# A Mamba-style decoder layer with routed experts: 48 identity products in place of 120 on TensorE, between the routing and the first expert slot

## The chip, the cores and the metric

The kernel runs on one core of one Trainium2 chip. The metric is the time of one execution on the device in microseconds; the median of three runs stands for a kernel. Times inside an execution count from the first instruction of the profiled one. PE is TensorE, DVE is VectorE, ACT is ScalarE, POOL is GpSimd and SP is SyncE, which here only issues transfers.

## What is computed

One pre-norm decoder layer over 32 tiles of 128 tokens with 256 features, in three parts, each added to its input:

```python
x = x + mamba(layernorm(x))              # in-proj, causal conv, silu, scan over tokens, gate, out-proj
x = x + cross_attention(layernorm(x), ctx)
x = x + moe(layernorm(x))                # 8 experts, top-1

# moe, for each token (x stands for its input):
assign = argmax(x @ centroids.T)         # the expert of the token
xhat = (x - mean) * rsqrt(var + 1e-5)
h = relu((xhat * ln_g[e] + ln_b[e]) @ w1[e].T + b1[e])    # 256 -> 1024
y = x + h @ w2[e].T + b2[e]                               # 1024 -> 256
out = a * y + (1 - a) * x                # a = sigmoid of the token's affinity to e
```

The change touches nothing of this. It lies between the second and the third part.

## The kernel before

The five engines each run one program written out by hand, and semaphores order them. PE's program has three parts. The first works through 8 groups of 4 tiles (projections, scan helpers). The second, `step_b`, again takes 8 groups through the attention and the affinities; its last piece is `prefix(G - 1)` (L773 and L776), which counts the tokens of each expert for the last group. The third runs 39 expert slots, each of 128 rows of tokens that share one expert.

Between the second and the third part other engines have work to do ahead of the first slot. POOL writes the token rows, sorted by expert, to memory (`rows_out`, L449). DVE turns the counts into tables: which expert a slot has, and where its rows begin (L1420 to L1449). SP waits for these tables and for all rows, and then issues the loads of the first four slots and of b2, in this order: rows of slot 0 (L342), `w1` of slot 1 (L336), rows 1, `w1` 2, rows 2, rows 3, b2 (L356), `w1` 3. The `w1` of slot 0 is issued earlier. Then SP waits for `d_h_done`, that is for slot 0 to be done with its buffer, before it issues the `w1` of slot 4.

POOL runs `normal(s)` for a slot when its rows are there: L494 makes `xhat` (the normalised rows) and signals `d_xhat`, L498 the scaled rows that are added at the end. `normal(2)` also waits for the transposes of slot 0, `normal(3)` for those of slot 1.

PE's program for the slots begins like this:

```python
keep_clock(KEEP)        # KEEP identity products, nobody reads them (L535)
xT(0, 0)                # waits for d_xhat; two transposes of xhat (L820)
keep_clock(4)
hidden(0, 0, 0)         # first product of slot 0 (L831); waits for w1 and for DVE's affine
xT(1, 1)
for s in range(PEEL):
    slot(s, s, 0)       # hidden(s+1), xT(s+2), y_part(s)
```

`keep_clock(n)` issues n products of the 128x128 identity with itself into PSUM bank 3; each f32 product is two passes in the profile, a weight load and a matmul record for each. It waits for no semaphore and signals none.

In a slot, DVE's `affine` (L1461) scales the transposed `xhat` into `xT_d`; `hidden` multiplies it by `w1` in 32 passes (L831); ACT (L1071, L1076) and DVE (L1469, L1475) apply the bias and relu and split the result into a high and a low part; `y_part` multiplies these by `w2` in 24 passes (L843 to L845), whose parts ACT (L1083) and DVE (L1481) make. DVE's program waits for the load of b2 once, ahead of its slot 0 and so ahead of `affine` for slot 2. The loads, the transposes and the products of later slots are issued ahead of their turn.

Of the kernel before, what the change touches and what calls it, by code (L numbers as in the profile page):

```python
# [32 lines left out]
def decoder_program(nc, x, ctx, ctx_t, in_w_t, dt_w_t, dt_b, out_w_t, wq_t, wk_t, wv, bv, lane_w,  # L33
# [24 lines left out]
    with ExitStack() as stack:  # L58
# [213 lines left out]

        ROW_SIGNS = 16
        PEEL = 4
        KEEP = 120
        LOOP = SLOTS // RING * RING

        block = stack.enter_context(nc.Block())
# [250 lines left out]
        def _(pe):  # L529
            matmul = nc.tensor.matmul  # L530

            def keep_clock(n):

                for _ in range(n):
                    matmul(bank[3][:, 0:P], ident[:, :], ident[:, :], start=True, stop=True)  # L535
# [281 lines left out]
            def xT(s, k):  # L817
                pe.wait_ge(S["d_xhat"], s + 1)
                for d in range(KD):
                    mm = nc.tensor.transpose(bank[0][:, d * P:(d + 1) * P], xhat_d[:, k % 2, d * P:(d + 1) * P], ident[:, :])  # L820
                mm.then_inc(S["d_xT_done"], 1)
# [32 lines left out]

            keep_clock(KEEP)
            xT(0, 0)
# [724 lines left out]
```

## Time and profile before

| | |
|---|---|
| median of three runs | 663.46 us (662.87 to 665.72) |
| the profiled execution | 662.92 us |
| its span, first to last instruction | 661.1 us |
| PE busy | 607.4 us, 92% of the span |
| DVE, ACT, POOL busy | 530.2, 401.7, 297.7 us |
| mean granted clock of TensorE | 0.953 |
| all identity products (L535) | 272 passes, 34.6 us |

The 1.8 us between the profiled execution and its span lie outside the instructions. A granted clock of 1.00 is 2.4 GHz, 0.50 is 1.2 GHz. Busy times of PE count the products that nobody reads as well. Where a row ends in brackets, it gives the idle time of that engine just ahead of the instruction and what ended it.

### The profile page before, as it was taken

How to read it: one execution, taken by the hardware profiler on the slowest of the kernel's cores; microseconds unless marked ns; L12 is line 12 of the kernel's file. 1: busy time of each engine (PE TensorE's matmuls, PEld its weight loads, DVE VectorE, ACT ScalarE, POOL GpSimd, SP SyncE). 2: the span in 40 equal slices, each digit the busy share in tenths (PEclk: the TensorE clock that was granted, in tenths of full speed). 3: DMA queues.
4: the chain of work that ended last, by engine and by line, in shares of the span. 5: the costliest groups of instructions: out<-in, count | busy, mean ns of one | idle time of the engine just before them, and what ended most of it. 6: DMA issues, size and time to landing. Idle time of an engine off the chain costs nothing.

```text
span 661.1 us, 14007 instructions
## 1 busy us (share of the span) xinstructions
PE 607.4 (92%) x4178; PEld 547.4 (83%) x4178; DVE 530.2 (80%) x1251; ACT 401.7 (61%) x824; POOL 297.7 (45%) x276
## 2 busy tenths in 40 slices
PE   4969899899999769999999999999999999999992
PEld 4656676677776648998998999999999999999992
DVE  3779999999989585677577139999999899999992
ACT  3688788887886545655431026666666666666660
POOL 3104042141231363377857115466566575665631
PEclk7989999999999789888896999999999999999996
DMA  9700000000000003355472714565655656665600
GB/s 297 213 2 1 0 2 0 0 0 0 1 0 1 1 16 97 112 171 167 161 247 94 288 64 135 188 202 194 204 189 178 217 187 210 180 214 166 227 14 1
DMA packets 43737, 76.69 MB, mean 116 GB/s; under 512 B 3280, under 2 KB 31185, under 8 KB 43573
## 3 DMA queue, kind: packets, MB, share of 16 engines
q1 hardware_dynamic: 40020, 66.66, 31.6%
q0 software_dynamic: 3408, 8.53, 3.5%
q10 hardware_dynamic: 272, 1.05, 0.4%
q8 instruction: 19, 0.31, 0.2%
q14 instruction: 18, 0.14, 0.1%
HBM read 66.62 MB, written 10.52 MB: 117 GB/s over the span
## 4 chain that ended last, share of the span: by engine, by line
PE 72%; DVE 10%; ACT 9%; issue 5%; POOL 1%; DMA 1%; ACTq 0%; DVEq 0%; POOLq 0%
PE bank L831 21%; PE bank L843 6%; PE bank L845 6%; PE bank L844 6%; PE bank L612 5%; PE bank L535 5%; PE bank L555 4%; DVE xc L1141 3%; PE bank L749 2%; PE bank L734 2%; PE bank L558 2%; ACT xnA L885 2%; ACT sp L916 2%; PE bank L743 2%; ACT sp L911 2%
## 5 line engine op out<-in xcount | busy, mean ns | idle before, releaser
L831 PE MATMUL bank<-arena,w 128*128 128x128 f32 x1248 | 145.8, 275 | 1.1 <-DVE arena L1461 1.1
L831 PEld LDWEIGHTS bank<-arena,w 128*128 128x128 f32 x1248 | 142.8, 192 | 1.5 <-issue 1.5
L1083 ACT ACTIVATE w_hi<-w_sb 128x1024 fp32r (+1 forms) x78 | 81.9, 1051 | 60.1 <-PE bank L845 60.1
L401 POOL TENSOR_TENSOR yv<-yv,gz 128x512 f32<-128x512 f32 x32 | 53.1, 1669 | 141.6 <-DVE yv L1166 141.6
L1481 DVE TENSOR_TENSOR w_lo<-w_sb,w_hi 128x1024 fp32r<-128x1024 f32 x78 | 98.0, 1258 | 3.4 <-ACT w_hi L1083 1.5
L843 PE MATMUL bank<-w_hi,hT_hi 128*128 128x256 f32 x312 | 92.0, 295 | 2.1 <-DVE arena L1488 2.1
L845 PE MATMUL bank<-w_hi,hT_lo 128*128 128x256 f32 x312 | 88.8, 285 | 0.0
L844 PE MATMUL bank<-w_lo,hT_hi 128*128 128x256 f32 x312 | 88.7, 284 | 0.0
L1071 ACT ACTIVATE arena<-bank,lane_sb 128x128 f32<-128x128 f32 x156 | 44.6, 369 | 59.1 <-PE bank L831 45.5
L494 POOL TENSOR_SCALAR x_flat<-x_flat 128x256 f32<-128x256 f32 x39 | 55.0, 1410 | 48.1 <-DMA x_flat<-expert_rows 31.1
L505 POOL DMA_INDIRECT layer_out<-arena,scatter_cols x39 | 39.6, 1016 | 81.0 <-DVE arena L1496 74.2
L1141 DVE SCALAR_TENSOR_TENSOR xc<-bank,lane_sb,xc 128x508 f32<-128x508 f32 (+2 forms) x96 | 64.6, 737 | 10.2 <-ACT xc L891 10.1
L612 PE MATMUL bank<-outw,yv 128*128 128x256 f32 x256 | 61.7, 397 | 6.6 <-POOL yv L401 6.5
L498 POOL TENSOR_SCALAR x_flat<-x_flat 128x256 f32<-128x256 f32 x39 | 61.3, 1573 | 6.7 <-POOL x_flat L494 6.7
L612 PEld LDWEIGHTS bank<-outw,yv 128*128 128x128 f32 x256 | 49.7, 199 | 16.7 <-POOL yv L401 9.9
L843 PEld LDWEIGHTS bank<-w_hi,hT_hi 128*128 128x128 f32 x312 | 60.3, 193 | 2.3 <-DVE arena L1488 2.3
L844 PEld LDWEIGHTS bank<-w_lo,hT_hi 128*128 128x128 f32 x312 | 60.3, 193 | 0.0
L845 PEld LDWEIGHTS bank<-w_hi,hT_lo 128*128 128x128 f32 x312 | 60.2, 193 | 0.0
L1461 DVE TENSOR_SCALAR arena<-bank,lane_sb 128x128 f32<-128x128 f32 x78 | 28.4, 405 | 38.4 <-PE bank L820 37.8
L239 POOL TENSOR_TENSOR small<-small 128x4 f32<-128x4 f32 (+1 forms) x24 | 29.6, 1233 | 60.8 <-DVE small L233 55.7
L1475 DVE TENSOR_TENSOR hT_lo<-arena,hT_hi 128x512 fp32r<-128x512 f32 x78 | 53.3, 684 | 0.1
L1076 ACT ACTIVATE hT_hi<-arena 128x512 fp32r<-128x512 f32 x78 | 48.7, 624 | 3.7 <-DVE arena L1469 2.1
(176 smaller groups left out, 1251.7 us busy)
## 6 DMA issues: line engine op xcount, KB each, us to landing
w<-in_w_t SPq DMA_DIRECT2D x39, 1024.0 KB, 5.3
w_sb<-in_w_t SPq DMA_DIRECT2D x8, 1024.0 KB
x_flat<-expert_rows SPq DMA_DIRECT2D x39, 132.0 KB, 2.1
x_flat<-in_x SPq DMA_DIRECT2D x1, 3072.0 KB, 15.3
arena<-in_ctx_t SPq DMA_DIRECT2D x8, 256.0 KB, 2.9
arena<-in_ctx SPq DMA_DIRECT2D x8, 256.0 KB, 2.9
expert_rows<-arena SPq DMA_DIRECT2D x1, 1056.0 KB, 8.1
uu<-in_in_w_t ACTq DMA_DIRECT2D x1, 1024.0 KB, 6.5
```

The costliest lines, as they stand in the source:

```text
L401: nc.gpsimd.tensor_tensor(yv[:, c, :], yv[:, c, :], gz[par][:, c, :], ALU.mult) \
L494: nc.gpsimd.tensor_scalar(xhat_d[:, k % 2, :], r[:, 0:D], r[:, RSTD + 1:RSTD + 2], r[:, NBIAS + 1:NBIAS + 2], ALU.mult, ALU.add).then_inc( ...
L498: nc.gpsimd.tensor_scalar(r[:, 0:D], r[:, 0:D], r[:, BASE_SCALE:BASE_SCALE + 1], r[:, NBIAS:NBIAS + 1], ALU.mult, ALU.add).then_inc(S["d_b ...
L612: mm = matmul(bank[j // 2][:, (j % 2) * D:(j % 2) * D + D], yv[:, c, j * P:(j + 1) * P], outw_sb[:, c, :], start=(c == 0), stop=(c == KI - 1))
L831: mm = matmul(bank[2 + 2 * par + half][:, f * P:(f + 1) * P], w1_now[k][:, d * F + at:d * F + at + P], xT_d[:, d, :], start=(d == 0), stop ...
L843: matmul(bank[6][:, 0:D], hT_hi[par][:, f, :], w2_hi[:, f, :], start=(f == 0), stop=False)
L844: matmul(bank[6][:, 0:D], hT_hi[par][:, f, :], w2_lo[:, f, :], start=False, stop=False)
L845: mm = matmul(bank[6][:, 0:D], hT_lo[par][:, f, :], w2_hi[:, f, :], start=False, stop=(f == KF - 1))
L1083: act_(w2_hi[:, 4 * half:4 * half + 4, :], split(w2_sb[:, bass.ds(e * (KF * D) + half * 4 * D, 4 * D)], 4), ACT.Copy).then_inc(S["d_w2_hi" ...
L1141: stt(late, split(bank[2 + c][:, :], GB)[:, :, 0:T - tap], conv_w_sb[:, c, 3 - tap:4 - tap], late, ALU.mult, ALU.add).then_inc(S["a_taps"], 1)
L1475: v.tensor_tensor(hT_lo[par][:, fs, :], hT_d[:, fs, :], hT_hi[par][:, fs, :], ALU.subtract) \
L1481: v.tensor_tensor(w2_lo[:, fs, :], split(w2_sb[:, bass.ds(e * (KF * D) + half * 4 * D, 4 * D)], 4), w2_hi[:, fs, :], ALU.subtract).then_in ...
```

## The change

The number of identity products between `prefix(G - 1)` and `xT(0, 0)` goes from 120 to 48. The four behind `xT(0, 0)` and the twelve at the start of the program stay, and so do all waits and the programs of the other engines.

```diff
@@ -272,7 +272,7 @@
 
         ROW_SIGNS = 16
         PEEL = 4
-        KEEP = 120
+        KEEP = 48
         LOOP = SLOTS // RING * RING
```

## Rows read from the trace of the kernel before

**Rows 1.** The page: busy time, slices of the span, a group of lines

```profile
PE 607.4 (92%) x4178; PEld 547.4 (83%) x4178; DVE 530.2 (80%) x1251; ACT 401.7 (61%) x824; POOL 297.7 (45%) x276
...
PE   4969899899999769999999999999999999999992
...
PEclk7989999999999789888896999999999999999996
...
L494 POOL TENSOR_SCALAR x_flat<-x_flat 128x256 f32<-128x256 f32 x39 | 55.0, 1410 | 48.1 <-DMA x_flat<-expert_rows 31.1
```

**Rows 2.** The chain that ended last, 345 to 420 us: start us, us, what

```profile
353.69 1.65 PE bank L776 x8
355.35 29.16 PE bank L535 x240
384.51 0.22 PE bank L820 x2
```

**Rows 3.** Timeline of PE, 345 to 425 us: start us, us, engine line op

```profile
355.20 29.31 PE L535 MATMUL bank<-ident 128*128 128x128 f32 x240
384.35 0.38 PE L820 MATMUL bank<-ident,x_flat 128*128 128x128 f32 x2
...
389.29 0.38 PE L820 MATMUL bank<-ident,x_flat 128*128 128x128 f32 x2
390.77 3.81 PE L831 MATMUL bank<-arena,w 128*128 128x128 f32 x32 [1.10 <-DVE arena L1461]
394.42 0.38 PE L820 MATMUL bank<-ident,x_flat 128*128 128x128 f32 x2
...
397.51 3.74 PE L831 MATMUL bank<-arena,w 128*128 128x128 f32 x32
```

**Rows 4.** Timeline of POOL, 364 to 392 us

```profile
365.83 1.17 POOL L494 TENSOR_SCALAR x_flat<-x_flat 128x256 f32<-128x256 f32 x1 [3.95 <-DMA x_flat<-expert_rows]
...
370.19 0.56 POOL L494 TENSOR_SCALAR x_flat<-x_flat 128x256 f32<-128x256 f32 x1 [2.46 <-DMA x_flat<-expert_rows]
...
384.90 0.56 POOL L494 TENSOR_SCALAR x_flat<-x_flat 128x256 f32<-128x256 f32 x1 [13.41 <-PE bank L820]
```

**Rows 5.** One line, L535, 360.5 to 384 us: durations, first and last start

```profile
L535 PE MATMUL bank<-ident x213: 275/275/275, 360.2 to 383.9; 128*128 128x128 f32 x107
```

**Rows 6.** Timeline of DVE, 364 to 403 us

```profile
384.77 0.73 DVE L1461 TENSOR_SCALAR arena<-bank,lane_sb 128x128 f32<-128x128 f32 x2 [18.20 <-PE bank L820]
...
391.57 1.48 DVE L1475 TENSOR_TENSOR hT_lo<-arena,hT_hi 128x512 fp32r<-128x512 f32 x2
395.00 0.73 DVE L1461 TENSOR_SCALAR arena<-bank,lane_sb 128x128 f32<-128x128 f32 x2 [1.95 <-PE bank L820]
```

**Rows 7.** One line, L342, row loads issued 363 to 370 us

```profile
L342 SPq DMA_DIRECT2D x_flat<-expert_rows x4: 345/350/365, 363.5 to 369.6; - x4
...
DMA to landing us min/median/max: 2.1/4.6/6.2
```

**Rows 8.** One line, L336, weight loads issued 364 to 372 us

```profile
L336 SPq DMA_DIRECT2D w<-in_w_t x3: 373/382/384, 364.7 to 371.2; - x3
...
DMA to landing us min/median/max: 5.0/7.1/8.4
```

**Rows 9.** One line, L356, the b2 load

```profile
L356 SPq DMA_DIRECT2D x_flat<-in_b x1: 433/433/433, 370.0 to 370.0; - x1
...
DMA to landing us min/median/max: 7.1/7.1/7.1
```

**Rows 10.** Windows, PE alone: stretch, us, PE busy (count), granted clock, DMA share, GB/s

```profile
349.65:359.97 10.32, 9.14 (x44) 0.50 0.24 86
...
389.50:390.80 1.30, 0.20 (x3) 1.00 0.41 35
643.90:646.00 2.10, 0.01 (x1) 1.00 0.00 0
646.70:650.00 3.30, 3.30 (x18) 0.50 0.00 0
```

## The prediction

> **What bounds the kernel now.** I read the page first. PE is busy for 92% of the span, and in slices 16 to 39 of its row every digit is a 9 [rows 1]. That alone doesn't say that PE's work is needed, since the products of L535 count as busy and nobody reads them. So I read the chain that ended last around the change [rows 2]. It runs from the last count of the routing (L776) into 29.16 us of L535, and from there straight into the transposes of slot 0 (L820). On this chain the block of identity products is the link between routing and slots. No wait stands between L535 and L820.
>
> Being on the chain is still not enough: a link that is taken out may show another one right behind it. The question is when the first transpose could have started without the block. PE's timeline has the block at 355.20 and L820 at 384.35, which is 29.15 us [rows 3]. L820 needs nothing but `xhat` of slot 0, which L494 on POOL makes: it starts at 365.83, when the rows of slot 0 have landed, and takes 1.17 us, so `xhat` is there at 367.00 [rows 4]. PE reaches L820 17.35 us later than that. All routing work on DVE and POOL lies ahead of that L494. Therefore at most about 17.3 us can be had by shortening the block, and everything up to that is real, provided that what follows can move forward as well.
>
> **The change, step by step.** It removes 72 products, 144 passes of PE. It adds nothing, moves no instruction past another and adds no wait.
>
> The price of a pass: between 360.2 and 383.9 us there are 213 starts of L535, each with the same duration of 275 ns [rows 5]. The 275 ns overlap, so the price is the distance of the starts: (383.9 - 360.2) / 212 = 0.1118 us. The part of the block that is removed can be taken from its end, where the clock was granted in full; the clock had been at half from 349.65 to 359.97 and rose while the block ran [rows 10]. Both kernels run the same instructions up to there, so the slow start of the block remains in both. 144 x 0.1118 = 16.1 us.
>
> The shorter block then ends such that L820 starts at 384.35 - 16.1 = 368.25 us. That is 1.25 us behind the `xhat` of slot 0 (367.00), so PE does not wait for POOL and the full 16.1 us come off here. Of the 17.35 us that were there to be had, 1.2 us stay unused.
>
> As to the price, the Trainium skill, TensorE: Matmul & The Clock Gate, section Back-to-back issue gap, gives about 81 ns for a product of 128 columns in a stream of weight loads and products; by that figure the removed part would be worth 144 x 0.081 = 11.7 us, an estimate. The rows here show 112 ns for a pass of an f32 product, and they decide.
>
> Now what follows. PE's program behind the block depends on others, and each of these must come 16.1 us earlier too.
>
> `affine` for slot 0 on DVE: DVE had been idle for 18.20 us when L820 released it [rows 6]. It moves in full.
>
> `xhat` of slot 1: L494 at 370.19 takes 0.56 us and ends at 370.75 [rows 4]. Its transposes move from 389.29 to 373.2 [rows 3]. 2.4 us spare.
>
> `xhat` of slots 2 and 3: in the kernel before POOL did the third L494 at 384.90 only because it waited 13.41 us for PE's L820 [rows 4]; that wait moves with PE. What is then next is the landing of the rows. The last of the four row loads is issued at 369.6, and the longest of the four takes 6.2 us, so all rows are there by 375.8 at the latest [rows 7]. With the mean L494 of the whole kernel (1.41 us, [rows 1]) `xhat` of slot 2 is there at 377.2. The transposes of slot 2 move from 394.42 to 378.3 [rows 3]: 1.1 us spare even with these bounds taken together.
>
> `w1` of slots 1 to 3: the three loads are issued between 364.7 and 371.2, in order, and take 5.0 to 8.4 us [rows 8]. Slot 1's: 364.7 plus even the longest 8.4 is 373.1, needed at 390.77 - 16.1 = 374.7. Slots 2 and 3: there by 371.2 + 8.4 = 379.6; slot 2's products move from 397.51 to 381.4 [rows 3], slot 3's come later. The load for slot 4 is freed by PE earlier by the same 16.1 us, and will queue behind the others; it has three slots of some 6.7 us (397.51 - 390.77, [rows 3]) until its products.
>
> b2: issued at 370.0, landed 7.1 us later, at 377.1 [rows 9]. DVE waits for it behind L1475 of slot 0, which ends at 391.57 + 1.48 = 393.05, or 376.95 after the change. DVE so waits some 0.15 us. The next thing that it must do in time is `affine` of slot 2, at 395.00, or 378.9 after the change [rows 6]. 1.8 us spare. This is a cover that was 16 us thick before and is now thin: if b2 came 3 us later, PE would lose about 1.2 us.
>
> So the tightest covers are 1.1 to 1.8 us, none is exceeded, and all 39 slots move forward as one. From slot 2 on they go at the pace of PE in both kernels. The cost of the change elsewhere I take as nothing, as PE's stream up to 368 us and the programs of the others are the same.
>
> The sum: 662.92 (the profiled execution, 661.1 of it span) - 16.1 = 646.8 us. The median of the runs is 0.54 us above the profiled one, so the median after should be 663.46 - 16.1 = 647.3 us, and the new span about 645.0.
>
> Two ends of the unknown. On the good side, the clock falls once at the very end: after 2.10 us without a product (643.9 to 646.0) it is at half from 646.70 to 650.00 [rows 10]. Whether it does this again after everything has moved is not certain; if not, up to half of 3.3, 1.65 us, come on top: 645.7. On the bad side, where the block meets a clock that is already up, its 96 passes take 10.7 us and not 13, the `xhat` becomes the later one, and up to 1.2 us of the gain are missing: 648.5. I take neither; both ends stay in the range.
>
> **The rivals.**
>
> *The clock falls in the first slots.* The long block may have held the clock up for what comes after it: with the block 16 us shorter, the gap behind slot 0's first products, 389.50 to 390.80 with 0.20 us of work [rows 10], comes 13 us after the rise and not 30. Against it: that gap left the clock at 1.00, the block still has some 8 us at full clock ahead of it, and the slots after it are dense. For it: after the 2.10 us gap the clock did fall. A fall costs at most half of its length: 1.65 us for one like that of 646.70 (3.3 us), 5.2 us for one like that of 349.65 (10.32 us). That gives 649 to 652.5 us. This is the case that a rule of the Trainium skill speaks for (TensorE: Matmul & The Clock Gate, Why this matters for your kernels, with Part 4, PE-mode transpose): gaps between bursts bring the clock back to half, and transposes do not count as busy for it. The trace agrees on the end of the kernel, and not on the gap in the first slot. Chance 0.07.
>
> *A transfer is late.* The loads that PE's block had hidden now run beside slot 0. The one with the thinnest cover is b2, and `xhat` of slot 2 is next. Each us of delay beyond 1.8 or 1.1 us costs one us; 2 to 4 us of it would give 648.5 to 651. Against it: nothing new is in the queues until the `w1` of slot 4, and that stands behind them. Chance 0.06.
>
> *It does nothing.* That would need a wait at L820 for something as late as 384. The 18.20 us on DVE and the 13.41 us on POOL, both ended by PE's L820 [rows 4, 6], say that the others waited for PE and not PE for them. 663.5 us. Chance 0.01.
>
> *Slower.* One mechanism can do it: the clock, once fallen in the first slot, stays at half through the slots, which in part run beside the loads. At half clock PE loses at most half the time; to eat 16.1 us it must stay down for 32 us, nearly five slots of 6.7 us, and beyond that the kernel is slower than before, by half of each further us (a low clock of 45 us would give 670). The longest low stretch in this region was 10.32 us, with narrow products and a gap in it [rows 10]. Chance 0.02.
>
> **How the numbers follow.** The full 16 us: 0.84, with its own range 645.7 to 648.5; a fallen clock 0.07; a late transfer 0.06; nothing 0.01; slower 0.02. The range for 8 in 10 takes the likeliest case with a little for the scatter of the runs (662.87 to 665.72 before) and the near parts of the two mild rivals: 645.0 to 650.0. A measurement of this kernel can tell about 0.5%, 3.3 us, from no change. The first three cases, 0.97, are all faster by more; I give 0.96 to faster, 0.02 to the same and 0.02 to slower.
>
> **What would show it.** Right: L535 with 96 passes in the block, about 13 us long, and L820 at about 368.2 directly behind it, with no wait for POOL; POOL's third L494 near 375 and released by a transfer or by PE, no longer with 13 us of idle time; DVE waiting less than 1 us at b2; the first L831 of slot 1 near 374.7 and of slot 2 near 381.4; the granted clock 1.00 from 360 to the last slot. Wrong in the first step: a gap between L535 and L820. Wrong in the second: `affine` of slot 2 or L831 of slot 1 with a wait for a transfer ahead of it. Wrong by the clock: L831 in the first slots at a longer spacing and PEclk under 1.00 in slices 23 to 26. The prediction as a whole is wrong if the time comes out above 650.

## The result and the profile after

The changed kernel takes 646.38 us (median of four runs, 644.64 to 648.82) against 664.59 us (four runs, 662.87 to 666.81) for the kernel before. The ratio is 0.9727, with a 95% interval of 0.9677 to 0.9776. Run again on another occasion (`e_keep48` below) it gave 0.9732 (0.9700 to 0.9764). The forecast of 647.3 us is a ratio of 0.9757 to the median it started from, and lies inside both intervals.

The profiled execution took 648.82 us, with a span of 646.8 us, 14.3 us less than before. First the page: PE's busy share and the clock in 40 slices, which answer to [rows 1].

```profile
PE 594.3 (92%) x4034; PEld 533.9 (83%) x4034; DVE 531.6 (82%) x1251; ACT 402.2 (62%) x824; POOL 294.8 (46%) x276
...
PEclk8999999999999797988879799999999999999997
```

PE is as full as before. A busy share of 92% in both kernels is a good warning: 16 us of unread products went, and the share did not move. The chain that ended last tells it better; these are the pieces that answer to [rows 2]:

```profile
357.07 1.65 PE bank L776 x8
358.72 13.00 PE bank L535 x96
371.73 0.22 PE bank L820 x2
```

The block is still a link of the chain, 13.00 us long in place of 29.16, and it still runs into L820 without a wait. The timeline of PE, which answers to [rows 3]:

```profile
356.87 1.85 PE L776 MATMUL bank<-arena,ones 128*128 128x32 f32 x8
...
358.57 13.15 PE L535 MATMUL bank<-ident 128*128 128x128 f32 x96
...
371.56 0.38 PE L820 MATMUL bank<-ident,x_flat 128*128 128x128 f32 x2
...
381.63 0.38 PE L820 MATMUL bank<-ident,x_flat 128*128 128x128 f32 x2
...
384.72 3.74 PE L831 MATMUL bank<-arena,w 128*128 128x128 f32 x32
```

From L535 to L820 it is 371.56 - 358.57 = 12.99 us, against 29.15 before: 16.16 us less. From L820 to the products of slot 2 it is 384.72 - 371.56 = 13.16 us, exactly as before (397.51 - 384.35). So nothing behind the block gave any of it back. POOL and DVE, which answer to [rows 4, 6]:

```profile
369.08 1.25 POOL L494 TENSOR_SCALAR x_flat<-x_flat 128x256 f32<-128x256 f32 x1 [3.92 <-DMA x_flat<-expert_rows]
...
371.99 0.73 DVE L1461 TENSOR_SCALAR arena<-bank,lane_sb 128x128 f32<-128x128 f32 x2 [2.08 <-PE bank L820]
...
373.27 0.55 POOL L494 TENSOR_SCALAR x_flat<-x_flat 128x256 f32<-128x256 f32 x1 [2.21 <-DMA x_flat<-expert_rows]
...
376.80 0.55 POOL L494 TENSOR_SCALAR x_flat<-x_flat 128x256 f32<-128x256 f32 x1 [2.25 <-DMA x_flat<-expert_rows]
...
378.79 1.65 DVE L1475 TENSOR_TENSOR hT_lo<-arena,hT_hi 128x512 fp32r<-128x512 f32 x2
...
382.21 0.28 PE L843 MATMUL bank<-w_hi,hT_hi 128*128 128x256 f32 x1
```

`xhat` of slot 0 is there at 369.08 + 1.25 = 370.33, and PE takes it 1.23 us later. POOL's third L494 is no longer released by PE after 13 us, but by a transfer after 2.25 us. DVE waited 18.20 us for the first L820 before and 2.08 us now.

And b2, which answers to [rows 9]:

```profile
L356 SPq DMA_DIRECT2D x_flat<-in_b x1: 432/432/432, 373.3 to 373.3; - x1
...
DMA to landing us min/median/max: 7.1/7.1/7.1
```

It lands at 373.3 + 7.1 = 380.4. DVE is through with L1475 at 378.79 + 1.65 = 380.44, so it doesn't wait for it, by a hair.

Now the account of the 14.3 us, from the two traces:

| stretch | before | after | difference |
|---|---|---|---|
| start to the first L535 of the block | 355.20 | 358.57 | +3.37 |
| the block, to L820 of slot 0 | 29.15 | 12.99 | -16.16 |
| to L831 of slot 2 | 13.16 | 13.16 | 0.00 |
| to the last L1083 but one, ahead of the last slot's `y_part` | 245.06 | 245.06 | 0.00 |
| to the last L505 | 10.13 | 8.63 | -1.50 |
| to the end | 8.40 | 8.39 | -0.01 |

Two lines of it are not the block's. Both are the clock. In windows, PE alone (stretch, us, PE busy and count, granted clock, DMA share, GB/s), the kernel before has this:

```profile
243.00:251.00 8.00, 6.66 (x24) 0.79 0.00 0
...
329.00:340.00 11.00, 11.00 (x80) 0.84 0.50 147
...
640.00:651.00 11.00, 8.50 (x57) 0.84 0.01 2
```

and the changed kernel this:

```profile
243.00:251.00 8.00, 6.68 (x17) 0.57 0.00 0
...
329.00:340.00 11.00, 11.00 (x66) 0.69 0.45 145
...
627.00:637.00 10.00, 7.22 (x59) 1.00 0.00 0
```

In the stage of the out-projection (243 to 251 us) and again in the attention (329 to 340) the clock was at half for longer in the profiled execution of the changed kernel, with the same instructions. The chain shows what the first of these costs: the last L612 lasts 8.63 us up to 252.97 before and 10.23 us up to 254.54 after, 1.57 us of the 3.37. It also shows the second: its L743 stands at 326.26 before and 327.90 after, its L749 behind that stretch at 344.75 and 348.04, so the distance grows from 1.64 to 3.29 us. Two executions of one program differ by this as well, as the experiments show. At the end it goes the other way: in this profile the clock is not at half during the last slot's `y_part` (0.84 before, 1.00 after), and 1.50 us are saved there.

### The profile page after: what moved, and what is told of

Read it like the earlier page. It is cut to its first block, busy times and chain, and to the rows that moved or that the text cites. A ratio compares the mean times of both kernels' runs of the same rounds, so it can differ in the third digit from the quotient of the medians.

```text
span 646.8 us, 13719 instructions
## 1 busy us (share of the span) xinstructions
PE 594.3 (92%) x4034; PEld 533.9 (83%) x4034; DVE 531.6 (82%) x1251; ACT 402.2 (62%) x824; POOL 294.8 (46%) x276
## 4 chain that ended last, share of the span: by engine, by line
PE 72%; DVE 10%; ACT 10%; issue 5%; DMA 1%; POOL 1%; ACTq 0%; DVEq 0%; POOLq 0%
PE bank L831 22%; PE bank L843 6%; PE bank L845 6%; PE bank L844 6%; PE bank L612 6%; PE bank L555 4%; DVE xc L1141 3%; PE bank L535 2%; PE bank L734 2%; PE bank L749 2%; PE bank L558 2%; ACT xnA L885 2%; ACT sp L916 2%; PE bank L743 2%; ACT sp L911 2%
## 5 line engine op out<-in xcount | busy, mean ns | idle before, releaser
L831 PE MATMUL bank<-arena,w 128*128 128x128 f32 x1248 | 145.9, 275 | 1.1 <-DVE arena L1461 1.1
L831 PEld LDWEIGHTS bank<-arena,w 128*128 128x128 f32 x1248 | 142.8, 192 | 1.5 <-issue 1.5
L1083 ACT ACTIVATE w_hi<-w_sb 128x1024 fp32r (+1 forms) x78 | 81.9, 1051 | 60.2 <-PE bank L845 60.2
L505 POOL DMA_INDIRECT layer_out<-arena,scatter_cols x39 | 39.5, 1013 | 83.6 <-DVE arena L1496 76.6
L612 PE MATMUL bank<-outw,yv 128*128 128x256 f32 x256 | 63.2, 404 | 6.2 <-POOL yv L401 6.2
L494 POOL TENSOR_SCALAR x_flat<-x_flat 128x256 f32<-128x256 f32 x39 | 51.5, 1322 | 30.5 <-DMA x_flat<-expert_rows 30.5
L498 POOL TENSOR_SCALAR x_flat<-x_flat 128x256 f32<-128x256 f32 x39 | 62.3, 1598 | 6.7 <-POOL x_flat L494 6.7
L612 PEld LDWEIGHTS bank<-outw,yv 128*128 128x128 f32 x256 | 50.7, 203 | 16.7 <-POOL yv L401 9.5
L1475 DVE TENSOR_TENSOR hT_lo<-arena,hT_hi 128x512 fp32r<-128x512 f32 x78 | 53.5, 686 | 0.1
```

The source lines that it names most:

```text
L494: nc.gpsimd.tensor_scalar(xhat_d[:, k % 2, :], r[:, 0:D], r[:, RSTD + 1:RSTD + 2], r[:, NBIAS + 1:NBIAS + 2], ALU.mult, ALU.add).then_inc( ...
L498: nc.gpsimd.tensor_scalar(r[:, 0:D], r[:, 0:D], r[:, BASE_SCALE:BASE_SCALE + 1], r[:, NBIAS:NBIAS + 1], ALU.mult, ALU.add).then_inc(S["d_b ...
L612: mm = matmul(bank[j // 2][:, (j % 2) * D:(j % 2) * D + D], yv[:, c, j * P:(j + 1) * P], outw_sb[:, c, :], start=(c == 0), stop=(c == KI - 1))
L831: mm = matmul(bank[2 + 2 * par + half][:, f * P:(f + 1) * P], w1_now[k][:, d * F + at:d * F + at + P], xT_d[:, d, :], start=(d == 0), stop ...
L1083: act_(w2_hi[:, 4 * half:4 * half + 4, :], split(w2_sb[:, bass.ds(e * (KF * D) + half * 4 * D, 4 * D)], 4), ACT.Copy).then_inc(S["d_w2_hi" ...
L1475: v.tensor_tensor(hT_lo[par][:, fs, :], hT_d[:, fs, :], hT_hi[par][:, fs, :], ALU.subtract) \
```

## The experiments

All take the changed kernel and alter one thing. The first four shared a chip and the runs of the kernel before (662.71 us, 661.75 to 663.51), the second four likewise (664.38 us, 661.98 to 666.79).

**84 products.** The point halfway.

```diff
-        KEEP = 48
+        KEEP = 84
```

> 84 identity products, halfway between the two kernels. Theory 1 (the block stands on the chain, and nothing behind it holds the slots back): 36 products fewer than before are 72 passes x 0.112 = 8.1 us; median about 656.5 us, ratio 0.988; block about 21.1 us, L820 straight behind it. Theory 2 (the gain of the change comes mainly from the clock or from a shifted phase, not from the passes): no such proportion, within 3 us of either of the two kernels. As the time ahead of the block moves by some 3 us from profile to profile, the length of the block is the sharper number.

Measured: 653.77 us, ratio 0.9863 (0.9847 to 0.9879). In PE's timeline:

```profile
354.06 1.85 PE L776 MATMUL bank<-arena,ones 128*128 128x32 f32 x8
355.77 21.91 PE L535 MATMUL bank<-ident 128*128 128x128 f32 x168
377.51 0.38 PE L820 MATMUL bank<-ident,x_flat 128*128 128x128 f32 x2
...
390.67 3.74 PE L831 MATMUL bank<-arena,w 128*128 128x128 f32 x32
```

The block is 377.51 - 355.77 = 21.74 us long, 0.6 us more than expected; from it to slot 2 it is 13.16 us again. Between 48 and 84 products lie 8.75 us for 72 passes, of which 8.05 are the passes at 0.1118 us. The rest is about what the clock explains: it rose 6.1 us into this block and 4.6 us into the one with 48 (granted clock 0.63 from 361.5 to 362.0 us here, 0.83 from 363.0 to 363.5 there), and 1.5 us more at half clock cost about 0.75. Half the products, half the gain: theory 1. The median is 2.7 us under the expected 656.5, which was counted from 664.59; beside it the kernel before took 662.71, and the ratio is near the expected 0.988.

**36 products.** The block ends before the inputs of slot 0 are there.

```diff
-        KEEP = 48
+        KEEP = 36
```

> 36 identity products. Theory 1: 12 products less than 48 would be 2.7 us, but xhat of slot 0 is there only 11.8 us after the block begins; with the clock low at its start the block lasts about 10.3 us, L820 waits about 1.5 us for POOL, and 1.2 to 1.3 us are gained over 48: 645 us, ratio about 0.971. Theory 2 (PE's gap of 1.5 us ahead of the slots brings the clock down): slots 0 and 1 run with L831 spaced 0.2 us in place of 0.114, 1.5 us or more are lost, 647 us or above.

Measured: 648.35 us, ratio 0.9786 (0.9769 to 0.9803). Theory 1 fell here. The timeline of PE and its windows:

```profile
354.09 1.85 PE L776 MATMUL bank<-arena,ones 128*128 128x32 f32 x8
355.80 9.88 PE L535 MATMUL bank<-ident 128*128 128x128 f32 x72
368.01 0.44 PE L820 MATMUL bank<-ident,x_flat 128*128 128x128 f32 x2 [2.34 <-POOL x_flat L494]
...
369.37 5.44 PE L831 MATMUL bank<-arena,w 128*128 128x128 f32 x32
...
382.84 3.74 PE L831 MATMUL bank<-arena,w 128*128 128x128 f32 x32
```

```profile
365.70:368.00 2.30, 0.00 (x0) 1.00 0.52 87
...
369.30:372.60 3.30, 3.28 (x16) 0.51 1.02 411
```

The bracket of L820 now names POOL and 2.34 us. After that gap the clock is at half for most of slot 0's products: they last 5.44 us and not 3.81, 1.63 us lost. That is the rival with the falling clock, in the place where it was put, at its lower price. This block was also shorter than I expected, 9.9 us and not 10.3, since the clock rose earlier in it, and so the gap was longer.

**No products.**

```diff
-        KEEP = 48
+        KEEP = 0
```

> No identity products between routing and slot 0. Theory 1 (the block also raises the clock for the slots, and that is all that it is good for): PE idles for nearly 12 us, L820 starts 11.9 us after the last product of the routing, and slot 0 runs at half clock until the clock rises; 32 passes of L831 at 0.21 us in place of 0.114 cost 3.1 us for each slot so run; 3 to 6 us more than with 36 products, 648 to 651 us, and still well under the kernel before. Theory 2 (the clock rises as late after an idle stretch as at the start of the block, some 5 us, and the rest is hidden by waits): within 1.5 us of 36 products. Theory 3 (the clock stays down through several slots): above 655 us.

Measured: 647.20 us, ratio 0.9768 (0.9745 to 0.9791).

```profile
354.82 1.86 PE L776 MATMUL bank<-arena,ones 128*128 128x32 f32 x8
368.34 0.69 PE L820 MATMUL bank<-ident,x_flat 128*128 128x128 f32 x2 [11.66 <-POOL x_flat L494]
368.82 1.91 PE L535 MATMUL bank<-ident 128*128 128x128 f32 x8
370.52 4.15 PE L831 MATMUL bank<-arena,w 128*128 128x128 f32 x32
...
382.71 3.74 PE L831 MATMUL bank<-arena,w 128*128 128x128 f32 x32
```

```profile
356.60:368.30 11.70, 0.08 (x1) 0.50 0.34 104
368.30:371.60 3.30, 3.26 (x16) 0.53 1.03 411
371.60:375.00 3.40, 3.29 (x30) 1.00 1.04 402
```

PE idles for 11.66 us and the clock is at half all the while. Then it rises about 3.1 us into the work of slot 0 (0.53 over the 3.30 us from 368.30). The two transposes and the four products behind them are slow (1.91 us in place of 1.06 for the four), the products of slot 0 hardly (4.15 in place of 3.81). Theory 1 named the mechanism rightly and priced it too high; the measured time is theory 2's.

**b2 loaded last.** It takes away the cover that I had called thin.

```diff
-            sp_.dma_start(b2_sb, b2.rearrange("(o e) d -> o e d", o=1).broadcast_to([P, E, D])).then_inc(S["ld_b2"], 16)
             slot_w1(3, 3, expert(3))
+            sp_.dma_start(b2_sb, b2.rearrange("(o e) d -> o e d", o=1).broadcast_to([P, E, D])).then_inc(S["ld_b2"], 16)
```

> 48 products as in the changed kernel, with the load of b2 issued behind w1 of slot 3 instead of ahead of it. It probes the thin cover. Theory 1 (DVE's wait for b2 had about 1.8 us spare): b2 lands some 1.3 to 2.5 us later, DVE waits at the head of slot 0's work, affine of slot 2 moves by 0 to 0.8 us, and so does the end: within 1 us of the changed kernel, not to be told by the clock on the wall, but to be seen as a longer idle time of DVE ahead of L1461 for slot 2. Theory 2 (the order of the loads matters for w1 too): L831 waits for a transfer, 2 us or more lost.

Measured: 648.37 us, ratio 0.9770 (0.9745 to 0.9796). The timelines of PE and DVE:

```profile
371.41 0.38 PE L820 MATMUL bank<-ident,x_flat 128*128 128x128 f32 x2
...
381.48 0.38 PE L820 MATMUL bank<-ident,x_flat 128*128 128x128 f32 x2
...
384.79 3.81 PE L831 MATMUL bank<-arena,w 128*128 128x128 f32 x32
```

```profile
383.91 0.73 DVE L1461 TENSOR_SCALAR arena<-bank,lane_sb 128x128 f32<-128x128 f32 x2 [3.58 <-DMA x_flat<-in_b]
```

DVE now waits for b2, 3.58 us in all, and `affine` of slot 2 comes 2.43 us behind the transposes of slot 2 (381.48) and not 0.58 as in the changed kernel. Yet slot 2's products start only 13.38 us behind L820 of slot 0 in place of 13.16: 0.22 us lost for a delay of 1.85 us. PE is in slot 0's `y_part` in the meantime, and needs `affine` of slot 2 only behind that. So the end moved by less than 1 us, as theory 1 said, and there is more room than it gave: it had `affine` of slot 2 move by 0 to 0.8 us, and that moved by 1.85.

**48 products again**, with no edit, beside the next three.

> The changed kernel again, beside 42, 36 and 0 products on one chip. Theory 1 (the price is in the passes, and the few us by which profiles differ are the clock in the stages ahead of the block): L535 to L820 again 13.0 us, ratio 0.975 to 0.977, that is 16 us under the kernel before; whatever the start of the block, the same distance from L820 to slot 2's L831, 13.2 us. Theory 2 (the 18 us of the first comparison were real): ratio 0.973 again.

Measured: 646.56 us, ratio 0.9732 (0.9700 to 0.9764). The block is 371.42 - 358.32 = 13.10 us long, from there to slot 2 it is 384.58 - 371.42 = 13.16 us:

```profile
356.61 1.85 PE L776 MATMUL bank<-arena,ones 128*128 128x32 f32 x8
...
371.42 0.38 PE L820 MATMUL bank<-ident,x_flat 128*128 128x128 f32 x2
...
384.58 1.61 PE L831 MATMUL bank<-arena,w 128*128 128x128 f32 x13
```

By the block theory 1 holds. The ratio is theory 2's number, but its interval reaches to 0.9764 and so into theory 1's 0.975 to 0.977; it does not decide. What the medians show beyond 16 us is not in the block.

**42 products.**

```diff
-        KEEP = 48
+        KEEP = 42
```

> 42 products, the number for which the block ends about when xhat of slot 0 is there. Theory 1 (xhat is the next bound): L535 to L820 about 12.2 us, 0.7 us less than with 48, PE's gap under 1 us, the clock stays up, 0.5 us or so faster than 48: ratio about 0.975. Theory 2 (any gap ahead of the slots brings the clock down): L831 of slot 0 lasts 5.4 us and not 3.8, and it is 1 us slower than 48.

Measured: 647.53 us, ratio 0.9744 (0.9711 to 0.9778).

```profile
355.46 11.79 PE L535 MATMUL bank<-ident 128*128 128x128 f32 x84
367.26 0.20 PEld L820 LDWEIGHTS bank<-ident,x_flat 128*128 128x128 f32 x2 [0.21 <-POOL x_flat L494]
367.27 0.44 PE L820 MATMUL bank<-ident,x_flat 128*128 128x128 f32 x2
...
368.62 3.81 PE L831 MATMUL bank<-arena,w 128*128 128x128 f32 x32
```

L535 to L820 is 11.81 us, 1.2 us less than with 48. There is no gap in PE's products, but their weight load (PEld) waited 0.21 us for POOL: the block ends just when `xhat` is there. Slot 0's products last 3.81 us. In the trace theory 1 holds; in the medians nothing of the 1.2 us can be told.

**36 products again.**

> 36 products a second time. In the first profile PE waited 2.34 us for POOL, and the clock was at half for most of slot 0: L831 took 5.44 us in place of 3.81. Theory 1 (the gap is the cause, each time): the same again, and 1 us slower than 48. Theory 2 (it depends on where in the run the gap falls, so on chance): L831 of slot 0 at 3.8 us in this profile, and the median within 1 us of 48.

Measured: 645.81 us, ratio 0.9725 (0.9692 to 0.9759).

```profile
355.32 11.15 PE L535 MATMUL bank<-ident 128*128 128x128 f32 x72
367.44 0.44 PE L820 MATMUL bank<-ident,x_flat 128*128 128x128 f32 x2 [0.96 <-POOL x_flat L494]
...
368.79 3.81 PE L831 MATMUL bank<-arena,w 128*128 128x128 f32 x32
```

```profile
366.50:367.40 0.90, 0.00 (x0) 1.00 0.87 73
367.40:372.60 5.20, 5.14 (x43) 1.00 0.99 377
```

This time the clock rose later in the block, so the block lasted longer and the gap was 0.96 us, not 2.34. The clock stayed up. The expected numbers of theory 2 came out. In these two profiles the outcome went with how far into the block the clock rose, 3.4 us the first time and 6.0 us now; more than two profiles would be needed to call that the cause.

**No products again.**

> No products a second time. In the first profile slot 0's two transposes and four identity products ran at half clock, but the clock was back early in L831 of slot 0. Theory 1 (without the block the slots begin some 12 us after the routing at a low clock, and lose 1 to 3 us there, the same as the block's surplus over xhat): within 1.5 us of 48, ratio 0.974 to 0.978. Theory 2 (the first run was lucky): the low clock reaches into slot 1, 3 us or more above 48.

Measured: 648.05 us, ratio 0.9748 (0.9718 to 0.9779). L820 waits 11.65 us, slot 0's products last 4.23 us. As the first time: theory 1.

Medians within 2 us of one another say little. The traces say more, if one measures from the last count of the routing (first L776) to the products of slot 2 (L831), which leaves out the clock in the stages ahead and at the end. Each number is the difference of two starts in PE's timeline:

| products | L776 to L831 of slot 2, us | PE's gap ahead of L820, us | slot 0's L831, us |
|---|---|---|---|
| 120 | 397.51 - 353.49 = 44.02 | none | 3.81 |
| 84 | 390.67 - 354.06 = 36.61 | none | 3.81 |
| 48 | 384.72 - 356.87 = 27.85 | none | 3.81 |
| 48, again | 384.58 - 356.61 = 27.97 | none | 3.81 |
| 48, b2 last | 384.79 - 356.79 = 28.00 | none | 3.81 |
| 42 | 380.48 - 353.75 = 26.73 | none | 3.81 |
| 36 | 382.84 - 354.09 = 28.75 | 2.34 | 5.44 |
| 36, again | 380.84 - 353.61 = 27.23 | 0.96 | 3.81 |
| 0 | 382.71 - 354.82 = 27.89 | 11.66 | 4.15 |
| 0, again | 381.79 - 353.81 = 27.98 | 11.65 | 4.23 |

From 120 to 48 the stretch falls with the passes. Below 48 that ends, and it lies between 26.73 and 28.75 us without an order. `xhat` of slot 0 is the next bound, as the 17.3 us of the prediction had it: L820 comes 13.50 to 13.92 us behind L776 in all five of these profiles, against 14.69 with 48. With no products, and in one of the two profiles with 36, half clock in slot 0 takes as much or more back behind L820. The best is 42, by 1.1 us in its one profile, which the medians don't resolve.

## Why the prediction was right

**The block is on the chain, and 17.3 us behind it could be had.** Right. The chain after has the same links, and with 36 and with no products L820 waits for POOL's L494, the bound that was named. No variant came under 26.73 us for the whole stretch, 17.3 us less than 44.02.

**144 passes at 0.1118 us, 16.1 us.** Measured 16.16 us between L535 and L820. The Trainium skill (TensorE: Matmul & The Clock Gate, Back-to-back issue gap) has about 81 ns per product, from which the prediction estimated 11.7 us; this trace shows 112 ns for a pass, and the measurement decides.

**L820 stays 1.25 us behind `xhat`.** Measured 1.23 us. Its place, 368.25, was 371.56 in fact, as the whole trace was 3.37 us later by then; 368.19 without that. For the same reason the span came to 646.8 us and not 645.0: 3.37 us were lost ahead of the block and 1.50 gained at the end, and neither was in the sum. That the median came within 0.9 us of the forecast while the profiled execution lay 2.0 us above its own is in part luck.

**What follows moves in full.** Right: 13.16 us to slot 2 and 245.06 us to the last slot in both. DVE's wait for b2 was forecast as 0.15 us and was none.

**The thin covers.** Here one step failed. I said that each us by which b2 came later than its 1.8 us would cost one. With b2 last, `affine` of slot 2 was 1.85 us later and PE lost 0.22. I had put the end of the cover at DVE's `affine`, while the real one is PE's arrival behind slot 0's `y_part`. Between L820 of slot 2 and L831 of slot 2 the timeline of PE has 3.1 us [rows 3], filled by `y_part`, and `affine` is through 1.3 us after that L820 (382.21 + 0.73 - 381.63). It did not matter to the sum, but the rival of a late transfer was priced too high by it. Its range does not follow from its own rule either: 2 to 4 us of delay less a cover of 1.1 us give 648.2 to 650.2, not 648.5 to 651.

**The clock at the end.** The good end of the unknown came about in the first profile: the fall in the last slot was gone, and 1.50 us with it (at most 1.65 was said). The gap of 2.1 us ahead of the last `y_part` is in all ten profiles. The clock fell behind it in three of them: the kernel before, 42 products and the first with 36. So the 1.50 us are not the change's to keep.

**The bad end of the range.** It had the sign wrong. A block of 96 passes at full clock would end early, and L820 would then start right behind `xhat`, at about 367.05 and not at 368.25. The kernel after would be 1.2 us faster and not slower; only against a kernel before with the same clock would the gain be smaller. It did not come up: in all eight profiles with a block the clock was at half when the block began.

**What I had not thought of: the clock ahead of the block.** I took the stages before it as the same to the microsecond. They run the same instructions, but the last count of the routing (L776) began anywhere from 353.5 to 356.9 us in the ten profiles. That may be where most of the difference between 16.1 and the 18.2 us of the first medians lies. It is not shown for the unprofiled runs, only that nothing between L535 and the last slot holds it. The medians of the kernel before (664.59, 662.71 and 664.38 us) differ by 1.9 us among themselves, which is as much as this difference.

**The rivals.** The falling clock did not happen with 48 products, since there was no new gap; it did with 36, once in two profiles, for 1.63 us. The 1.25 us that the change leaves unused keep such a gap away; that the clock would fall without them is not shown, as with 42 products and none unused it stayed up. The Trainium skill (TensorE: Matmul & The Clock Gate, Why this matters for your kernels) puts the fall behind idle gaps between bursts, longer ones than those that follow. The runs agree only in part: 2.34 us brought a fall once, 0.96 and 1.10 us none, and the gap of 2.1 us in the last slot brought one in three of ten profiles. What decides it stays open. *Slower* was far off: even with no products and the clock at half up to 371.4, the kernel was 15 to 16 us faster than before.

## What to carry to other kernels

Work that nobody reads, put in to bridge a wait, should be counted out to the arrival of the input that it waits for, and checked against the trace whenever anything ahead changes: here 29 us bridged a wait of 12. Price a dense stream by the distance of its starts and look for the next bound behind it, at the moment when its input is there; a little more filler than needed is cheap (1.2 us here), while a gap of 2.3 us cost 1.6 us in one profile. And where variants differ by less than the scatter of the runs, compare them between two marks in the trace.

## What the runs showed of the hardware

The identity products bring the clock up before slot 0, but this is worth little here: with none of them PE stood idle for 11.7 us at 1.2 GHz, and the products of slots 0 to 2 still began as early behind L776 as with 48, to 0.3 us.

The clock also falls while PE is never idle. From 322 to 340 us PE was busy in every microsecond in the profiles before and after, and the granted clock went from 1.00 to 0.50 at about 329.3 us in one and 332.5 in the other; from 329 to 340 it was 0.84 and 0.69. This is the attention stage, whose products of one and eight columns (L743, L749) stand between wider ones; that these bring the fall is not tested. With the same instructions, this fall and the one in the out-projection, where PE does have gaps, moved the start of the last part by 3.4 us between these two profiles, about half each.
